# Third sweep of a Chebyshev graph layer: loads of two blocks, pairs by two columns, fewer changes between kinds of products

## The chip, the cores and the metric

One NeuronCore of a Trainium2 chip runs the whole program. The metric is the time of one execution on the device in microseconds, median of several. TensorE is the matrix engine (PE in the rows), VectorE is DVE, ScalarE is ACT, GpSimd is POOL, SyncE is SP; SP issues the loads.

## What is computed

Cut from the reference; N = 8192, 64 features, `adj` is an 8192 x 8192 f32 matrix, stored dense.

```python
T_prev = x
out = T_prev @ weights[0]
T_curr = L_tilde @ x                       # L_tilde is adj
out = out + T_curr @ weights[1]
for k in range(2, 4):
    T_next = 2.0 * (L_tilde @ T_curr) - T_prev
    out = out + T_next @ weights[k]
    T_prev, T_curr = (T_curr, T_next)
x = _layernorm(x + out + bias)
Ax = adj @ x                               # second layer
outer = 0.01 * jnp.sum(x * Ax, axis=1, keepdims=True)
x = _layernorm(x + (1.0 - 0.1 * x - outer))
```

So four products with the same 256 MB matrix stand one behind another, and each needs the whole result of the one before.

## The kernel before

The matrix is cut into 16 x 16 blocks of 512 x 512 (1 MB each). Block (r, c) multiplies the columns' vector part c into the rows' part r. The kernel reads the blocks in three sweeps: down, up, and down again. Since a row of blocks is finished as soon as its last block is done, a sweep can do lower-triangle blocks of one product and upper-triangle blocks of another at the same time, so that four products need 634 block loads and not 1024. The third sweep (rows 2 to 15, `down3_rows`) does these kinds of blocks:

- a *split* block (`multiply_split`, L798): two products at once in an exact split of f32 into two reduced-precision parts. ScalarE rounds half a block into `a_high` (L620), VectorE subtracts the rounded half from the block and writes `a_low` over it in the ring (L1033), TensorE multiplies three times for each of 4 tiles (L818, L820, L822): 12 matmuls of 512 columns. `a_high` has room for 4 halves, so the rounding and the subtraction can be two blocks ahead of TensorE at most.
- the *diagonal* block of the row (`multiply_plain`, L834), kept in its buffer for a second product once the row's result y is known ("again", L834 as well).
- a *pair* (`multiply_pair`, L847): two blocks of the same column c and rows 2j and 2j+1 (or of one group) in plain f32 in both halves of the array, for the last product, which needs y of column c.

Row r of the third sweep has split blocks (r, 0) to (r, r-1) and the diagonal. In between stand the pairs that the y of earlier rows has made possible (`yielded`): "early" ones behind the second split block, "late" ones around the last split block. At the row's head its predecessor is finished: `turn_at=1` (behind the row's first item TensorE turns the sums, L891), `post_at=1` (VectorE normalises: `post`, nine operations from L1110 to L1080, of which two belong to the row before that), `again_at` (TensorE does the diagonal block's second product), `carry_at` (its sums are gathered). VectorE's program has the normalising behind the second half of the row's second item, so a split block that is third in the row is subtracted only behind it. Behind row 15 comes the closing part: pairs of rows 8, 9 and 12 to 15, column 15, and rows 10 and 11 alone, with the finishing of each group of rows.

A ring of 12 buffers of 1 MB takes the blocks (`a_ring`, SLOTS). `plan` writes the order of everything by hand: it walks the list of uses with its own costs (SPLIT_US, PLAIN_US, PAIR_US, LOAD_US), gives each block the buffer that is free first, and puts the load into SP's program behind waits for the last use of the buffers that it takes. Where two blocks are twins (`together`, `by_two`: same row, neighbouring columns) and a pair of buffers 2k and 2k+1 is free in time, one load brings both (2 MB). Twins stand in the first sweep only. SP issues the loads in the order of the plan and waits for the buffers of each in turn (L593 for two blocks, L604 for one).

Order of rows 13 to 15 of the third sweep before (S is a split block, Y(c) a pair of column c, D the diagonal): `S0 S1 Y(11) Y(11) [again] S2 ... S11 Y(12) S12 Y(12) D`, then `S0 S1 Y(12) Y(12) [again] S2 ... S12 Y(13) S13 Y(13) D`, then `S0 S1 Y(13) Y(13) [again] S2 ... S13 Y(14) Y(14) S14 Y(14) Y(14) D`.

## Time and profile before

| | |
|---|---|
| median of 3 runs | 1667.17 us (1665.58 to 1668.93) |
| profiled execution, its own time | 1668.51 us |
| its span, first to last instruction | 1666.7 us |
| mean granted TensorE clock | 0.994 |
| TensorE busy | 1628.1 us, 98% |
| VectorE busy | 1073.0 us, 64% |
| ScalarE busy | 821.2 us, 49% |
| GpSimd busy | 134.2 us, 8% |
| read from HBM | 664.96 MB, 400 GB/s over the span |
| loads | 383 of 1 MB, 124 of 2 MB, 2 of 512 KB, 2 of x |

The shares are means over stages with different limits, so the stages have to be read apart. A matmul's record overlaps with the next one's; the pace is the distance between starts. "Idle before" in a row names the time in which the engine had nothing to do and what ended it. The first sweep lasts until some 585 us, the second until 1020, the third until 1570, the closing part until the end.

### The profile page before, as it was taken

The numbers are of one execution on the slowest core, as the hardware profiler recorded it, in microseconds if no ns is written. First come the engines' busy times: TensorE is split into PE (matmuls) and PEld (weight loads), VectorE is DVE, ScalarE is ACT, GpSimd is POOL, SyncE is SP. The second block draws the span as 40 slices with busy tenths as digits, with TensorE's granted clock in tenths as the row PEclk, the third lists the DMA queues.
The fourth block names the chain that finished last, engine by engine and source line by source line (L and its number), as shares of the span: only waits on it lengthen the run. The fifth ranks groups of instructions, "written<-read, shape, count | busy, mean of one in ns | idle before, by whom it ended". The sixth has DMA issues, their size and how long they took to land.

```text
span 1666.7 us, 18532 instructions
## 1 busy us (share of the span) xinstructions
PE 1628.1 (98%) x7380; PEld 1037.5 (62%) x7380; DVE 1073.0 (64%) x1142; ACT 821.2 (49%) x879; POOL 134.2 (8%) x135
## 2 busy tenths in 40 slices
PE   8999999999999999999999999999999999999986
PEld 5444455565766777688888886556555665676432
DVE  1123334555767787788988987866666766777257
ACT  1112233444656665677777775544444554555111
POOL 0100000000011123000000000211111111000000
PEclk8999999999999999999999999999999999999999
DMA  9999999999999999999999996999999999999997
GB/s 394 411 421 429 427 429 427 427 428 426 428 427 427 426 372 363 353 356 375 375 378 376 375 380 265 408 402 412 410 422 421 421 421 421 421 421 421 421 422 299
DMA packets 76165, 668.26 MB, mean 401 GB/s; under 512 B 8496, under 2 KB 10672, under 8 KB 10928
## 3 DMA queue, kind: packets, MB, share of 16 engines
q1 hardware_dynamic: 73744, 664.96, 97.8%
q10 hardware_dynamic: 2336, 2.13, 0.4%
q8 instruction: 58, 0.95, 0.2%
q14 instruction: 27, 0.22, 0.0%
HBM read 664.96 MB, written 2.10 MB: 400 GB/s over the span
## 4 chain that ended last, share of the span: by engine, by line
PE 86%; DMA 11%; DVE 2%; ACT 1%; issue 0%; SPq 0%; DVEq 0%
PE acc L818 18%; PE acc L820 18%; PE acc L822 17%; PE acc L834 12%; DMA a_ring<-a_blocks 11%; PE spare L847 6%; PE side L847 3%; PE side L834 2%; PE spare L945 2%; PE spare L818 1%; DVE a_low L1033 1%; PE spare L822 1%; PE spare L820 1%; PE turned L891 1%; PE turned L847 1%; PE spare L834 1%
## 5 line engine op out<-in xcount | busy, mean ns | idle before, releaser
L1033 DVE TENSOR_TENSOR a_low<-a_ring,a_high 128x1024 fp32r<-128x1024 f32 x718 | 881.2, 1257 | 228.8 <-ACT a_high L620 214.9
L620 ACT ACTIVATE a_high<-a_ring 128x1024 fp32r<-128x1024 f32 x718 | 743.9, 1057 | 338.7 <-PE acc L822 226.1
L818 PE MATMUL acc<-a_high,operand 128*128 128x512 f32 x1320 | 524.9, 398 | 4.9 <-DVE a_low L1033 4.9
L820 PE MATMUL acc<-a_low,operand 128*128 128x512 f32 x1320 | 515.6, 391 | 0.0
L822 PE MATMUL acc<-a_high,operand 128*128 128x512 f32 x1320 | 515.0, 390 | 0.0
L834 PE MATMUL acc<-a_ring,raw 128*64 128x512 f32 x676 | 308.2, 603 | 3.8 <-DMA a_ring<-a_blocks 3.8
L834 PE MATMUL side<-a_ring,raw 128*64 128x512 f32 x656 | 305.9, 604 | 0.0
L818 PEld LDWEIGHTS acc<-a_high,operand 128*128 128x128 f32 x1320 | 248.3, 188 | 88.4 <-issue 20.3
L822 PEld LDWEIGHTS acc<-a_high,operand 128*128 128x128 f32 x1320 | 248.3, 188 | 53.6
L820 PEld LDWEIGHTS acc<-a_low,operand 128*128 128x128 f32 x1320 | 248.3, 188 | 48.8
L834 PEld LDWEIGHTS acc<-a_ring,raw 128*64 128x64 f32 x676 | 85.0, 137 | 151.9 <-issue 145.4
L847 PE MATMUL spare<-a_ring,raw 128*64 128x512 f32 x464 | 109.4, 598 | 1.9 <-DMA a_ring<-a_blocks 1.9
L1044 DVE TENSOR_TENSOR turn_in<-turn_in,side 64x512 f32<-64x512 f32 x29 | 20.0, 690 | 131.0 <-ACT turn_in L628 130.9
L628 ACT ACTIVATE turn_in<-acc 64x512 f32<-64x512 f32 (+1 forms) x43 | 25.5, 593 | 147.0 <-PE side L834 140.7
L834 PEld LDWEIGHTS side<-a_ring,raw 128*64 128x64 f32 x656 | 84.2, 137 | 13.6 <-issue 13.6
L772 POOL CAST operand<-raw 128x256 fp32r<-128x256 f32 x15 | 15.3, 1018 | 785.3 <-DVE raw L1080 785.3
L847 PEld LDWEIGHTS spare<-a_ring,raw 128*64 128x64 f32 x464 | 32.2, 136 | 61.5 <-issue 61.4
L660 ACT ACTIVATE stat<-stat,eps 128x4 f32<-128x4 f32 (+1 forms) x25 | 7.5, 298 | 104.4 <-DVE stat L1071 104.4
L847 PE MATMUL side<-a_ring,raw 128*64 128x512 f32 x208 | 50.8, 597 | 5.7 <-DMA a_ring<-a_blocks 5.7
L641 ACT ACTIVATE turn_in<-side 64x512 f32<-64x512 f32 x30 | 17.7, 590 | 78.2 <-PE side L834 77.8
L818 PE MATMUL spare<-a_high,operand 128*128 128x512 f32 x116 | 47.2, 407 | 4.3 <-DVE a_low L1033 4.3
L945 PEld LDWEIGHTS spare<-w_x,a_ring 64*128 64x128 f32 x256 | 31.6, 192 | 25.8 <-issue 25.8
(102 smaller groups left out, 810.4 us busy)
## 6 DMA issues: line engine op xcount, KB each, us to landing
a_ring<-a_blocks SPq DMA_DIRECT2D x383, 1024.0 KB, 9.9
a_ring<-a_blocks SPq DMA_DIRECT2D x124, 2048.0 KB, 17.0
a_ring<-x_halves SPq DMA_DIRECT2D x2, 1024.0 KB, 13.1
out<-total ACTq DMA_DIRECT2D x7, 256.0 KB, 9.5
a_ring<-a_blocks SPq DMA_DIRECT2D x2, 512.0 KB, 16.5
out<-total ACTq DMA_DIRECT2D x2, 128.0 KB, 1.7
sq<-weights SPq DMA_DIRECT2D x2, 64.0 KB, 3.0
bias_all<-bias ACTq DMA_DIRECT2D x1, 32.0 KB, 3.4
```

The source lines that it names most:

```text
L620: act.activation(a_high[:, n % HALVES, :], a_ring[:, b.slot, part], ACT.Copy).then_inc(s_high, 1)
L628: act.activation(turn_in[part, row.sums.place, :], bank_of(row.sweep, row.r)[part], ACT.Copy).then_inc(s_turn_a, 1)
L641: act.activation(turn_in[part, row.again_turn % 2, :], side[low, side_of(row), :], ACT.Copy).then_inc(s_again_a, 1)
L818: nc.tensor.matmul(bank, rounded, a_high[:, n % HALVES, part], start=first and t == 0, stop=False, skip_group_check=True)
L820: nc.tensor.matmul(bank, rounded, a_low[:, b.slot, t * wide:(t + 1) * wide], start=False, stop=False, skip_group_check=True)
L822: last = nc.tensor.matmul(bank, rest, a_high[:, n % HALVES, part], start=False, stop=False, skip_group_check=True)
L834: last = nc.tensor.matmul(to, source[:, t, :], a_ring[:, b.slot, t * wide:(t + 1) * wide], start=first and t < 2, stop=False, skip_group_c ...
L847: last = nc.tensor.matmul(group_bank(one.r // 2, (low, high)[k]), raw[:, one.c, t, :], a_ring[:, one.slot, t * wide:(t + 1) * wide], start ...
L891: last = nc.tensor.transpose(turned[:, bank, t, :], turn_in[:, turn % 2, t * P:(t + 1) * P], unit[:])
L945: last = nc.tensor.matmul(x_bank(n)[:, t, :], a_ring[part, block.slot, at:at + P], w_x[part, 2 * k:2 * k + 2].rearrange("f k g -> f (k g)" ...
L1033: nc.vector.tensor_tensor(a_low[:, b.slot, part], a_ring[:, b.slot, part], a_high[:, n % HALVES, :], ALU.subtract).then_inc(s_low, 1)
L1044: nc.vector.tensor_tensor(turn_in[low, place, :], turn_in[low, place, :], late, ALU.add).then_inc(s_turn_d, 1)
```

## The change

It marks split blocks of the third sweep as twins (two neighbouring columns, `by_two`, the diagonal with the last one in odd rows); pairs from column 8 on are made for two columns at a time (`column_pairs`), whose blocks are twins too; in rows up to 8 all new pairs are late; rows 9, 11 and 13 get no new pairs; the early pairs stand behind the first item and not the second; the product "again" stands behind the third split block where a row has no early pairs. In the closing part blocks are twins as well. The order of rows 13 to 15 is now: `S0 Y(10) Y(11) Y(10) Y(11) [again] S1 ... S12 D`, then `S0 S1 S2 [again] S3 ... S13 Y(12) Y(13) Y(12) Y(13) D`, then `S0 Y(12) Y(13) Y(12) Y(13) [again] S1 ... S14 Y(14) Y(14) Y(14) Y(14) D`. Rows 6, 7, 8, 9, 10 and 12 begin with three split blocks like row 14, rows 5 and 11 with early pairs like row 13.

```diff
--- before.py
+++ after.py
@@ -37,7 +37,13 @@
 
 AGAINS = 13, 15, 14, 12
 
+LATE_TO = 9
+
+MERGED_FROM = 8
+
 ALONE = 10, 11
+
+BY_TWO_FROM = 8
 
 SPLIT_US, PLAIN_US, PAIR_US, X_US, LOAD_US, MARGIN_US = 2.8, 1.8, 3.5, 0.9, 2.45, 10.0
 
@@ -193,6 +199,14 @@
 
     low, high = sorted((2 * j, 2 * j + 1), key=half_of)
     return Pair(Block(low, c, "y"), Block(high, c, "y"))
+
+
+def column_pairs(j, c):
+
+    one, other = pair(j, c), pair(j, c + 1)
+    for a, b in zip(one.halves, other.halves):
+        together(a[0], b[0])
+    return [one, other]
 
 
 def lone_pair(j):
@@ -253,6 +267,7 @@
 
 def down3_rows(nb, first_pair):
 
+
     def lower(r):
         return [Block(r, c, "split") for c in range(r)]
 
@@ -267,14 +282,28 @@
     rows[1].carry_at, rows[2].carry_at = 5, 4
     waiting = yielded(3)
     for r in range(5, nb):
-        new = yielded(r - 1)
-        n_late = len(new) if r == nb - 1 else len(new) // 2
+
+        last = diagonal(r)
+        before = by_two(lower(r) + ([last] if r % 2 else []))[:r]
+        if r - 1 < BY_TWO_FROM or r == nb - 1:
+            new = yielded(r - 1)
+            n_late = len(new) if r == nb - 1 or r < LATE_TO else len(new) // 2
+        elif r % 2:
+            new, n_late = [], 0
+        else:
+            new = [b for j in range(4) if r - 2 >= 2 * j + 2 for b in column_pairs(j, r - 2)]
+            new += [lone_pair(2)] if r - 2 <= 7 < r else []
+            n_late = len(new) // 4 * 2
         late, early = new[:n_late], waiting
         waiting = new[n_late:]
-        before = lower(r)
-        items = before[:2] + early + before[2:r - 1] + late[0::2] + before[r - 1:] + late[1::2] + [diagonal(r)]
-        row = Row(DOWN3, r, items, rows[-1], turn_at=1, post_at=1, again_at=items.index(before[2]))
-        row.carry_at = items.index(before[4]) + 1
+        if r % 2 or r - 1 < BY_TWO_FROM:
+            items = before[:1] + early + before[1:r - 1] + (before[r - 1:] + late if r >= MERGED_FROM else
+                                                            late[0::2] + before[r - 1:] + late[1::2]) + [last]
+        else:
+            items = before[:1] + early + before[1:] + late + [last]
+        again = 1 if len(early) >= 3 else 2 if early else 3
+        row = Row(DOWN3, r, items, rows[-1], turn_at=1, post_at=1, again_at=items.index(before[again]))
+        row.carry_at = items.index(before[again + 1]) + 1
         rows.append(row)
     return rows
 
@@ -287,10 +316,11 @@
     p.opening = [Block(r, c, "plain") for r, c in ((1, 1), (0, 0), (1, 0))]
     p.pairs = [Pair(p.opening[1], p.opening[2]), Pair(Block(0, 1, "y"), p.opening[0])]
     p.down3 = down3_rows(nb, p.pairs[1])
-    p.closing = [pair(4, c) for c in range(10, nb)]
+    p.closing = column_pairs(4, 10) + column_pairs(4, 12) + [pair(4, c) for c in range(14, nb)]
     p.closing[5:5] = [pair(j, nb - 1) for j in range(4)] + [lone_pair(6)]
-    p.closing += [lone_pair(4), pair(6, 14), pair(6, 15)]
-    p.closing += [Block(r, c, "plain") for r in ALONE for c in range(12, nb)]
+    p.closing += [lone_pair(4)] + column_pairs(6, 14)
+    p.closing += by_two([Block(r, c, "plain") for r in ALONE for c in range(12, nb)][:-2])
+    p.closing += [Block(ALONE[-1], c, "plain") for c in (nb - 2, nb - 1)]
     p.closing[-1].by_halves = True
     p.finishes = [Finish((2 * j, 2 * j + 1)) for j in range(nb // 2) if 2 * j not in ALONE] + [Finish((r,)) for r in ALONE]
     for f in p.finishes:
```

TensorE at the head of row 14, before: the last three matmuls of the split block (14, 1), two early pairs (L847), the product again (L834), and the first matmul of (14, 2). The turning (L891) stands 12 rows above.

```order
L818 MATMUL acc<-a_high,operand 128x512
L820 MATMUL acc<-a_low,operand 128x512
L822 MATMUL acc<-a_high,operand 128x512
L847 MATMUL side<-a_ring,raw 64x512 x8
L847 MATMUL turned<-a_ring,raw 64x512 x8
L834 MATMUL acc<-a_ring,raw 64x512
L834 MATMUL side<-a_ring,raw 64x512
L834 MATMUL acc<-a_ring,raw 64x512
L834 MATMUL side<-a_ring,raw 64x512
L818 MATMUL acc<-a_high,operand 128x512
```

The same place now: the last three matmuls of (14, 2), the product again, and the first of (14, 3). The turning (now L921) stands 24 rows above, two whole split blocks.

```order
L848 MATMUL acc<-a_high,operand 128x512
L850 MATMUL acc<-a_low,operand 128x512
L852 MATMUL acc<-a_high,operand 128x512
L864 MATMUL acc<-a_ring,raw 64x512
L864 MATMUL side<-a_ring,raw 64x512
L864 MATMUL acc<-a_ring,raw 64x512
L864 MATMUL side<-a_ring,raw 64x512
L848 MATMUL acc<-a_high,operand 128x512
```

The pairs are gone from the head of the row, and a third split block stands ahead of the product.

VectorE at the same place, now: the sums of row 13 gathered (L1074), the second half of (14, 1), the normalising (L1140 to L1110, L1158 and L1160 of the row before), then the halves of (14, 2) to (14, 4).

```order
L1074 TENSOR_TENSOR turn_in<-turn_in,side 64x512
L1063 TENSOR_TENSOR a_low<-a_ring,a_high 128x1024
L1140 TENSOR_TENSOR h<-total,turned 128x256
L1094 TENSOR_REDUCE stat<-h 128x4
L1096 SCALAR_TENSOR_TENSOR h<-stat,h 128x256
L1099 TENSOR_TENSOR sq<-h 128x256
L1101 TENSOR_REDUCE stat<-sq 128x4
L1158 TENSOR_TENSOR sq<-raw,turned 128x256
L1160 TENSOR_REDUCE dots<-sq 128x4
L1106 RECIPROCAL stat<-stat 128x4
L1110 TENSOR_TENSOR raw<-h,stat 128x256
L1063 TENSOR_TENSOR a_low<-a_ring,a_high 128x1024 x6
```

VectorE's operations and their order are those of before at this place; what moved is what TensorE has beside them.

SP's loads that are issued while TensorE is in row 14 and at the head of row 15, before (128x2048 is a load of one block for each partition, 128x4096 of two; `s_split`, `s_plain` and `s_again` tell of the use that frees the buffer):

```order
L604 DMA a_ring<-a_blocks 128x2048 [waits s_split] x11
L604 DMA a_ring<-a_blocks 128x2048 [waits s_plain] x2
L604 DMA a_ring<-a_blocks 128x2048 [waits s_split]
L604 DMA a_ring<-a_blocks 128x2048 [waits s_plain] x2
L604 DMA a_ring<-a_blocks 128x2048 [waits s_split] x2
L604 DMA a_ring<-a_blocks 128x2048 [waits s_plain] x4
```

and now:

```order
L628 DMA a_ring<-a_blocks 128x4096 [waits s_again,s_split]
L628 DMA a_ring<-a_blocks 128x4096 [waits s_split] x4
L634 DMA a_ring<-a_blocks 128x2048 [waits s_split] x2
L628 DMA a_ring<-a_blocks 128x4096 [waits s_split]
L634 DMA a_ring<-a_blocks 128x2048 [waits s_plain] x8
L634 DMA a_ring<-a_blocks 128x2048 [waits s_split]
L628 DMA a_ring<-a_blocks 128x4096 [waits s_plain] x3
```

Most loads in the split run are of two blocks; the load in the fourth row waits for the last two split blocks of row 14 and brings (4, 12) and (4, 13), and the eight behind it, one block each, wait for the pairs that follow. In all there are 177 loads of two blocks instead of 124, 53 more: 38 up to that place and 15 behind it.

## Rows read from the trace of the kernel before

**Rows 1.** The page: the span, and the GB/s line in 40 slices.

```profile
span 1666.7 us, 18532 instructions
GB/s 394 411 421 429 427 429 427 427 428 426 428 427 427 426 372 363 353 356 375 375 378 376 375 380 265 408 402 412 410 422 421 421 421 421 421 421 421 421 422 299
```

**Rows 2.** Table by stretches; columns as in its first row here, x counts instructions.

```profile
core 0: us, PE busy (x) PEld busy (x) DVE busy (x) ACT busy (x) POOL busy (x), PEclk, DMA share, GB/s
1042.00:1574.00 532.00, 532.00 (x2362) 326.42 (x2362) 347.82 (x373) 255.72 (x269) 50.66 (x39) 1.00 1.01 417
1574.00:1660.00 86.00, 70.20 (x324) 25.36 (x320) 51.36 (x109) 8.66 (x19) 0.40 (x1) 1.00 0.95 394
```

**Rows 3.** DMA issues at 960:1000, 590:620, 1210:1300, 1400:1500, 1472:1657.3; last number: median lead.

```profile
a_ring<-a_blocks SPq DMA_DIRECT2D x15, 1024.0 KB, 4.9
...
a_ring<-a_blocks SPq DMA_DIRECT2D x6, 2048.0 KB, 7.4
...
a_ring<-a_blocks SPq DMA_DIRECT2D x37, 1024.0 KB, 12.3
...
a_ring<-a_blocks SPq DMA_DIRECT2D x41, 1024.0 KB, 16.9
...
a_ring<-a_blocks SPq DMA_DIRECT2D x65, 1024.0 KB, 17.8
```

**Rows 4.** DMA view, load queue: 200 to 500 us (then its issues), and 1200 to 1600 us.

```profile
q1 hardware_dynamic: 8792, 128.06, 100.4%
a_ring<-a_blocks SPq DMA_DIRECT2D x59, 2048.0 KB, 20.0
...
q1 hardware_dynamic: 23093, 168.15, 101.1%
```

**Rows 5.** Timeline of TensorE, row 13; last row: chain of waits, a pair.

```profile
1405.96 0.59 PE L834 MATMUL side<-a_ring,raw 128*64 128x512 f32 x1
...
1406.39 0.59 PE L834 MATMUL side<-a_ring,raw 128*64 128x512 f32 x1
...
1406.92 0.50 PE L818 MATMUL acc<-a_high,operand 128*128 128x512 f32 x1
1407.26 0.40 PE L820 MATMUL acc<-a_low,operand 128*128 128x512 f32 x1
...
1434.38 3.65 PE L847 MATMUL spare<-a_ring,raw 128*64 128x512 f32 x16
...
1255.46 3.43 PE turned L847 x16
```

**Rows 6.** Timeline at the head of row 14: first TensorE, then VectorE.

```profile
1449.46 0.49 PE L818 MATMUL acc<-a_high,operand 128*128 128x512 f32 x1
...
1452.10 0.39 PE L822 MATMUL acc<-a_high,operand 128*128 128x512 f32 x1
...
1449.74 0.42 DVE L1110 TENSOR_TENSOR h<-total,turned 128x256 f32<-128x256 f32 x1 [0.62 <-PE turned L891]
...
1453.17 0.43 DVE L1080 TENSOR_TENSOR raw<-h,stat 128x256 f32<-128x256 f32 x1
1453.96 1.23 DVE L1033 TENSOR_TENSOR a_low<-a_ring,a_high 128x1024 fp32r<-128x1024 f32 x1 [0.37 <-ACT a_high L620]
```

**Rows 7.** Timeline at a row's head in the second sweep: VectorE, then TensorE.

```profile
695.66 0.42 DVE L1054 TENSOR_TENSOR operand<-raw,operand 128x256 fp32r<-128x256 f32 x1 [0.15 <-ACT operand L655]
696.61 3.50 DVE L1033 TENSOR_TENSOR a_low<-a_ring,a_high 128x1024 fp32r<-128x1024 f32 x3 [0.52 <-ACT a_high L620]
...
697.10 0.39 PE L822 MATMUL acc<-a_high,operand 128*128 128x512 f32 x1
697.89 0.50 PE L818 MATMUL acc<-a_high,operand 128*128 128x512 f32 x1 [0.40 <-DVE a_low L1033]
```

**Rows 8.** Timelines: TensorE at row 15's start and end, a load's issue, the last landing's wait.

```profile
1503.17 0.20 PE L878 MATMUL acc<-zero 128*128 128x64 bf16 x1
...
1569.61 3.60 PE L847 MATMUL acc<-a_ring,raw 128*64 128x512 f32 x16
...
1472.40 0.33 SPq L604 DMA_DIRECT2D a_ring<-a_blocks  x1
...
1657.30 1.08 PE L834 MATMUL spare<-a_ring,raw 128*64 128x512 f32 x4 [0.29 <-DMA a_ring<-a_blocks]
```

## The prediction

> **What bounds the kernel now.** I read the page first. Its span is 1666.7 us; TensorE is shown busy for 98% of it, and the GB/s line tells stages apart: some 427 in the first sweep, 377 in the second, 421 in most of the third, with a dip at 1020 to 1040 us [rows 1]. The table by stretches then shows that in the third sweep, from 1042 to 1574 us, TensorE is busy for all 532 us and the DMA engines too, at full clock; from 1574 to 1660 us TensorE is busy for 70.2 of 86 us [rows 2]. So the TensorE never waits for a block until the closing part, and there it waits for loads.
>
> Which of the two sets the end is told by the **lead**, the time from the issue of a load to its landing. A load is issued when TensorE has freed its buffer, one of twelve, so the lead is the time by which loads are queued ahead. Where TensorE bounds, as in the second sweep, the lead is at its floor: 4.9 us for a load of 1 MB, 7.4 us for one of 2 MB [rows 3]. In the third sweep it grows: 12.3 us at 1210 to 1300, 16.9 at 1400 to 1500, 17.8 after 1472 us [rows 3]. The load queue is never short of free buffers there, and moves 168.15 MB in 400 us, 2.49 us a block of 1.049 MB [rows 4]. The end is the last landing, at 1657.3 us, and 9.4 us of tail behind it [rows 8]. TensorE's surplus lies in the lead: it can be late by about 10 us at the end of row 14 (17.8 less 7.4) before the loads are late too, for blocks taken in the same order.
>
> **What the change does, term by term.**
>
> *Loads of two.* 177 loads of two blocks instead of 124, so 53 more, 38 of them ahead of the block that I use below and 15 behind it. In the first sweep 128.06 MB of loads of two take 300 us, 2.46 us a block against 2.49 [rows 4]. 106 blocks x 0.034 us = 3.6 us less DMA time, 1.0 us of it behind that block. Bounds: 0, if buffers aren't free, and 3.6 us.
>
> *Fewer changes of kind.* Ten split blocks in a row take 27.46 us from first matmul to the pair that follows, 2.72 each and some 0.2 for both ends; the first matmul after a change takes 0.34 us instead of 0.227, the last plain one 0.52 instead of 0.43, the last split one some 0.09 more: 0.30 us a change there and back [rows 5]. Rows 8 to 14 have one run of split blocks fewer each, row 5 one more: 6 x 0.30 = 1.8 us less TensorE work ahead of row 15.
>
> *Pairs moved.* A pair of two blocks takes 3.43 us [rows 5]. By the start of row 15 the changed kernel has not yet done two pairs, those of rows 4 to 7 with column 12: 6.9 us that come after instead of before, and nothing in the sum of work.
>
> *The cover that goes.* This is the term that decides. At the head of each row VectorE normalises the row just finished: it starts at 1449.74, 0.3 us behind the end of the turning on TensorE, and ends at 1453.60 [rows 6]. Only then does it subtract for the row's third split block, since its program has that behind the normalising. Before, TensorE has work for that time: the second split block, two early pairs and the product with the just finished row (8 to 12 us in all). In the changed kernel rows 6, 7, 8, 9, 10, 12 and 14 have no early pairs, and the product stands behind the third split block (see the order of row 14). TensorE then has only the second split block, from 1449.46 to where a third could start, 1452.33 (its last matmul at 1452.10 and 0.227 us) [rows 6]. The third can start at 1453.60 and 1.23 us for the subtraction [rows 6] and some 0.1 us: 1454.93. So TensorE stands still for 2.6 us. The second sweep shows the same wait in small: there VectorE has three operations in that place, until 696.08, and the third block starts 0.79 us behind the matmul before it instead of 0.227, a stall of 0.56 us [rows 7]. Seven rows x 2.6 = 18.2 us. Bounds: the 0.56 us of that nearest row, 3.9 us in all, if VectorE could start earlier; and 3.3 us, 23 us in all, with the 0.5 us that VectorE waits there for ScalarE's rounding [rows 7]. I take 2.6, since all its parts are of this stage. In rows 11, 13 and 15 four pairs stand at that place (13.7 us), and nothing is lost.
>
> Here the Trainium skill speaks against the change: Perfetto Trace Analysis, section Optimization Strategy, says that where the most-contended engine changes over time, interleaving the regimes may improve performance, and this change takes interleaving out. By that rule the sum would be a loss, by the loads of two alone a gain of 3.6 us; the trace agrees with the rule as far as the mixed order before has no wait of TensorE in 532 us.
>
> *What it does to the loads.* TensorE starts row 15 at 1503.2 us before [rows 8]. Now: + 18.2 - 1.8 - 6.9 = 1512.7. Ahead of that stand the diagonal block (1.8) and four pairs (13.8), so the last split block of row 14 ends at 1497.1. There the load of two into its buffers is issued (the row `[waits s_split]` alone ahead of the eight single loads, below); its second block is the 569th, with 65 behind it. At the floor it lands at 1497.1 + 7.4 = 1504.5. Before, the 569th block is issued at 1472.40 and lands 17.8 us later, at 1490.2 [rows 3, 8]. So the loads are **14.3 us behind** where they were: TensorE's lateness has eaten the whole lead, as the ring of twelve lets loads get no further ahead. From there TensorE has pairs (1.72 us a block) for 14 us twice, the loads flow without a gap to the end as before, and the 65 blocks take as long as before less 1.0 us. 14.3 - 1.0 = 13.3 us. TensorE itself would be through row 15 at 1569.6 + 18.2 - 2.1 = 1585.7 [rows 8] and has 70.2 us of work after 1574 and the 4.4 us before that [rows 2], 1660.3: ahead of the last landing, at 1670.6, so the loads set the end. The tail is unchanged.
>
> **Sum:** + 13.3 us on the profiled execution's 1668.5 (span 1666.7), that is 1681.8; that execution stands 1.3 us over the median of the runs, 1667.2, so the median comes to 1680.5. A difference of 0.2% (3.3 us) is about what a measurement of this kernel can tell from none.
>
> **Rivals.**
> 1. *The stalls are not there* (VectorE gets by, or the order holds TensorE busy). Then the last split block of row 14 ends at 1478.9, its load lands at 1487.6 or so, as the loads of two bring it (1490.2 - 2.6), and only their gain is left: 3.6 us, 1663.6. It decides as long as the seven together stay under 1487.6 - 1478.9 - 7.4 = 1.3 us. For it: the lead of 17.8 us. Against it: VectorE's 3.86 us against the one block of cover [rows 6], and the stall of 0.56 us that a far shorter piece leaves [rows 7]. Chance 0.11.
> 2. *The lead absorbs most of the stalls*: the loads flow on although TensorE is 16.4 us late, since some singles or earlier buffers are free. With the 10 us of spare lead used in full, 16.4 - 10.4 = 6 us late, less 3.6: + 2.4, 1669.6. Against it: the order is one in which 18 blocks of row 14's end and row 15's head are bunched behind 26 split ones. Chance 0.10; where this is a little kinder, it gives no change.
> 3. *The ring runs dry in the bunches.* Two bunches of pairs take 18 blocks in 34.3 us, in which 14 arrive, so they need 4 blocks landed ahead, and each pair now needs two loads of two. If only half of that is there, TensorE waits 2 x 2.46 = 4.9 us in each of the three bunches, and as it is what frees buffers, up to 10 of those 14.7 us come on top: 1690. For it: a buffer counts as free only with its neighbour. Against it: with TensorE late some 8 blocks are landed. Chance 0.08.
> 4. *The loads stay single, as the planner has its own rule for two*: then even rival 1 gives nothing. The order shows loads of two, so the chance is 0.01.
>
> The forecast has 0.70. Its own range: stalls of 2.0 to 3.2 us (+/- 4.2 us) and 2 us for the floor of the loads, 1674 to 1687. To hold 8 in 10 it is widened to the second rival and half way into the third: 1668 to 1688. Faster by over 0.2%: rival 1 in most, 0.10. Within 0.2%: what is left of it and the kinder part of rival 2, 0.10. Slower: 0.80.
>
> **What would show it.** In the profile of the changed kernel: seven idle times of TensorE of some 2.6 us in front of a split block's first matmul, put down to VectorE's subtraction, and none in rows 11, 13 and 15; the lead of the loads near its floor in the split runs up to row 14 (some 5 to 9 us where it was 17); a GB/s line under 421 from 1200 to 1500 us; TensorE waiting for loads in the closing as before; the last landing some 13 us later and the tail the same. No such idle times, or a lead that still grows beyond 12 us, would make it wrong.

## The result and the profile after

| | before | after |
|---|---|---|
| median | 1667.47 us (1665.58 to 1668.93, 4 runs) | 1689.11 us (1686.79 to 1689.95, 4 runs) |
| span of the profiled execution | 1666.7 us | 1688.1 us |
| mean granted TensorE clock | 0.994 | 0.989 |
| last landing of a load | 1657.3 us | 1675.1 us |
| span behind the last landing | 9.4 us | 13.0 us |

The changed kernel is slower: ratio 1.0127, 95% interval 1.0115 to 1.0139, so 21.6 us. The prediction had the sign and 13.3 us of it; the time lies 8.6 us above the 1680.5 predicted and 1.1 us above its range.

In the profiled executions the last landing is 17.8 us later, where 13.3 was predicted, and the tail is 3.6 us longer, where nothing was predicted. These two differences, 4.5 and 3.6 us, are all of what the predicted span (1680.0) lacks.

The page of the changed kernel, with its span, its GB/s line, and the group of the first matmul of each split tile (the last number is idle time before it and what ended it):

```profile
span 1688.1 us, 18532 instructions
GB/s 394 407 421 428 428 428 427 428 426 428 427 428 427 416 379 357 346 364 371 380 371 380 378 379 268 411 393 387 380 346 396 417 401 425 412 418 426 424 423 288
L848 PE MATMUL acc<-a_high,operand 128*128 128x512 f32 x1320 | 526.2, 399 | 21.8 <-DVE a_low L1063 21.8
```

In the third sweep the line of the kernel before stood at 421 or 422 from some 1210 us on [rows 1]; now it falls to 346 and stays under 421, but for one slice, until some 1520 us. TensorE waits 21.8 us for VectorE's subtraction in this group, over the whole program; in the same group of the kernel before it is 4.9 us.

The same table by stretches as [rows 2]:

```profile
core 0: us, PE busy (x) PEld busy (x) DVE busy (x) ACT busy (x) POOL busy (x), PEclk, DMA share, GB/s
1100.00:1200.00 100.00, 93.12 (x410) 56.78 (x409) 64.04 (x73) 45.43 (x49) 12.54 (x9) 1.00 0.97 383
1200.00:1300.00 100.00, 95.03 (x411) 58.13 (x411) 58.88 (x62) 44.20 (x46) 8.34 (x6) 0.97 0.94 373
1300.00:1400.00 100.00, 97.69 (x432) 63.08 (x430) 65.62 (x68) 50.93 (x52) 5.71 (x6) 0.98 0.98 410
1400.00:1500.00 100.00, 97.70 (x436) 67.34 (x433) 73.02 (x74) 57.44 (x58) 5.71 (x6) 1.00 1.00 419
1500.00:1600.00 100.00, 98.06 (x446) 53.42 (x444) 44.56 (x50) 33.84 (x35) 1.53 (x3) 1.00 1.01 423
```

TensorE was busy for all of the time from 1042 to 1574 us before [rows 2]; now it stands still for part of each stretch. And one thing is there that the prediction did not have: PEclk, the granted clock, is 0.97 and 0.98 of full speed in two stretches.

The head of row 14, that of [rows 6], in the timeline: TensorE, then VectorE.

```profile
1464.19 0.39 PE L852 MATMUL acc<-a_high,operand 128*128 128x512 f32 x1
1466.89 0.50 PE L848 MATMUL acc<-a_high,operand 128*128 128x512 f32 x1 [2.30 <-DVE a_low L1063]
...
1465.27 0.43 DVE L1110 TENSOR_TENSOR raw<-h,stat 128x256 f32<-128x256 f32 x1
1465.61 5.57 DVE L1063 TENSOR_TENSOR a_low<-a_ring,a_high 128x1024 fp32r<-128x1024 f32 x4
```

The last matmul of the second split block starts at 1464.19, the first of the third at 1466.89, 2.70 us later in place of 0.227: a **stall of some 2.45 us**. In it VectorE ends the normalising and subtracts. There are seven such places, rows 6 to 10, 12 and 14 (2.45 us in six, 2.82 in row 10), and none in rows 11, 13 and 15.

Behind three of the seven (rows 9, 10 and 12) the matmuls themselves are slow. Row 9, TensorE:

```profile
1223.28 0.39 PE L852 MATMUL acc<-a_high,operand 128*128 128x512 f32 x1
1225.97 0.59 PE L848 MATMUL acc<-a_high,operand 128*128 128x512 f32 x1 [2.31 <-DVE a_low L1063]
1226.36 0.63 PE L850 MATMUL acc<-a_low,operand 128*128 128x512 f32 x1
1226.79 0.63 PE L852 MATMUL acc<-a_high,operand 128*128 128x512 f32 x1
...
1229.35 0.54 PE L852 MATMUL acc<-a_high,operand 128*128 128x512 f32 x1
1229.73 0.39 PE L848 MATMUL acc<-a_high,operand 128*128 128x512 f32 x1
```

The starts are 0.43 us apart instead of 0.227: 512 columns at the lower of the two levels, 1.2 GHz. TensorE had been at 2.4 GHz and then stood for 2.45 us. It costs 1.6 us in row 9, and with rows 10 and 12 some 5 us. Which rows it strikes differs between executions: in the profile of experiment 3, with the same order in the third sweep, it is rows 9, 10 and 14, in that of experiment 10 rows 6, 9, 10 and 14. The Trainium skill's Perfetto Trace Analysis, section Matmul Optimizations, says that the matmul engine "dynamically scales power based on utilization, so it's important that matmuls execute back-to-back in batches"; the rows of rows 9, 10 and 12 agree, at 0.43 us a matmul, and those of rows 6, 7, 8 and 14 show the same stall without it.

The end of row 14's split run, row 15's start, and the load of two issued there (the DMA view's last number is its lead):

```profile
1501.92 13.95 PE L877 MATMUL spare<-a_ring,raw 128*64 128x512 f32 x64
...
1517.52 0.20 PE L908 MATMUL acc<-zero 128*128 128x64 bf16 x1
...
1502.07 0.33 SPq L628 DMA_DIRECT2D a_ring<-a_blocks  x1
...
a_ring<-a_blocks SPq DMA_DIRECT2D x1, 2048.0 KB, 8.2
```

It lands at 1510.3, where the prediction put the 569th block at 1490.2 in the kernel before, by the median lead [rows 3, 8]; that block's own landing there is at 1490.4.

The end of the closing part, TensorE, then a VectorE and a ScalarE row:

```profile
1653.44 5.07 PE L877 MATMUL side<-a_ring,raw 128*64 128x512 f32 x16 [4.82 <-DMA a_ring<-a_blocks]
1658.43 0.66 PE L921 MATMUL turned<-unit,turn_in 128*128 128x128 f32 x4
...
1673.83 0.66 PE L921 MATMUL turned<-unit,turn_in 128*128 128x128 f32 x4 [1.84 <-ACT turn_in L678]
1674.41 5.37 PE L864 MATMUL spare<-a_ring,raw 128*64 128x512 f32 x24
1680.48 0.65 PE L921 MATMUL turned<-unit,turn_in 128*128 128x128 f32 x4 [0.70 <-ACT turn_in L678]
...
1659.12 0.75 DVE L1174 TENSOR_TENSOR sq<-raw,turned 128x256 f32<-128x256 f32 x2 [1.65 <-PE turned L921]
...
1673.18 0.60 ACT L678 ACTIVATE turn_in<-acc 128x512 f32<-128x512 f32 x1 [1.52 <-DVE total L1110]
```

One pair now waits 4.82 us for both of its loads of two, and the turning for rows 8 and 9 (1658.43) stands behind it. So that turning comes 16.7 us ahead of the last landing; in the kernel before it starts at 1633.63, 23.6 us ahead:

```profile
1633.63 0.66 PE L891 MATMUL turned<-unit,turn_in 128*128 128x128 f32 x4
```

From there two groups of VectorE's finishing, some 6.9 us each, lead to the copy at 1673.18 that TensorE waits for. The last 24 matmuls stand behind the turning at 1673.83, 1.3 us ahead of the last landing, whatever has landed by then; before, the last 4 waited for the last landing alone [rows 8].

### The profile page after: what moved, and what is told of

Same layout as the page of the kernel before. It is cut to its first block, busy times and chain, and to the rows that moved or that the text cites. A ratio compares the mean times of both kernels' runs of the same rounds, so it can differ in the third digit from the quotient of the medians.

```text
span 1688.1 us, 18532 instructions
## 1 busy us (share of the span) xinstructions
PE 1632.7 (97%) x7380; PEld 1042.2 (62%) x7380; DVE 1070.8 (63%) x1142; ACT 822.8 (49%) x879; POOL 129.0 (8%) x135
## 4 chain that ended last, share of the span: by engine, by line
PE 85%; DMA 9%; DVE 4%; ACT 1%; issue 1%; DVEq 0%; SPq 0%; ACTq 0%
PE acc L848 18%; PE acc L850 17%; PE acc L852 17%; PE acc L864 13%; DMA a_ring<-a_blocks 9%; PE spare L877 6%; PE side L877 3%; PE spare L975 2%; DVE a_low L1063 2%; PE side L864 1%; PE turned L921 1%; PE spare L848 1%; PE spare L852 1%; PE spare L850 1%; PE turned L877 1%; PE spare L864 1%
## 5 line engine op out<-in xcount | busy, mean ns | idle before, releaser
L848 PE MATMUL acc<-a_high,operand 128*128 128x512 f32 x1320 | 526.2, 399 | 21.8 <-DVE a_low L1063 21.8
L1074 DVE TENSOR_TENSOR turn_in<-turn_in,side 64x512 f32<-64x512 f32 x29 | 20.0, 690 | 158.2 <-ACT turn_in L658 158.1
L658 ACT ACTIVATE turn_in<-acc 64x512 f32<-64x512 f32 (+1 forms) x43 | 25.5, 593 | 174.9 <-PE side L864 168.6
## 6 DMA issues: line engine op xcount, KB each, us to landing
a_ring<-a_blocks SPq DMA_DIRECT2D x177, 2048.0 KB, 15.8
```

Of the source, the lines that this page charges most:

```text
L658: act.activation(turn_in[part, row.sums.place, :], bank_of(row.sweep, row.r)[part], ACT.Copy).then_inc(s_turn_a, 1)
L848: nc.tensor.matmul(bank, rounded, a_high[:, n % HALVES, part], start=first and t == 0, stop=False, skip_group_check=True)
L1074: nc.vector.tensor_tensor(turn_in[low, place, :], turn_in[low, place, :], late, ALU.add).then_inc(s_turn_d, 1)
```

## The experiments

The ratios are to the kernel before, with a 95% interval. "Span" is that of the profiled execution. Where two changed versions are compared, each interval has 0.0009 to 0.0017 to either side, so the difference of two is known to 2 to 4 us.

**1. Normalise one item later where there are no early pairs** (the changed kernel):

```diff
-        row = Row(DOWN3, r, items, rows[-1], turn_at=1, post_at=1, again_at=items.index(before[again]))
+        row = Row(DOWN3, r, items, rows[-1], turn_at=1, post_at=1 if early else 2, again_at=items.index(before[again]))
```

> The changed kernel, with VectorE's normalising one split block later in the rows that begin with three split blocks (post_at 2 instead of 1). Theory 1, the uncovered normalising costs the time: the seven stalls of 2.45 us shrink to some 0.9 us, and with them go the three stretches at the lower clock behind a stall (5 us in all); TensorE starts row 15 about 16 us earlier, the loads' lead grows again, and only the closing part's 3.6 us and little else stays: 1668 to 1673 us. Rival, the bunching of pairs behind long split runs with a ring of 12 costs it: the stalls go but TensorE or the loads wait elsewhere, 1684 to 1689 us.

Measured: 1672.00 us, 1.0026 (1.0016 to 1.0035). TensorE at the head of row 6:

```profile
1112.14 0.39 PE L852 MATMUL acc<-a_high,operand 128*128 128x512 f32 x1
1112.88 0.64 PE L864 MATMUL acc<-a_ring,raw 128*64 128x512 f32 x1 [0.35 <-DVE raw L1110]
```

The third split block no longer waits; the product behind it waits for the normalised y, 0.35 us. The granted clock is full from 213 to 1572 us. So the seven stalls, with the lower clock that comes behind them, are worth 17.1 us of the 21.6, by the medians: the profiled execution here is the fastest of its ten, 1667.78 us.

**2. Fill the stalls** (the changed kernel; 40 products with zeros ahead of the third split block of the seven rows, which add nothing to the sums):

```diff
+                    if row.sweep == DOWN3 and k == 2 and all(b.kind == "split" for b in row.items[:3]) and row.r >= 5:
+                        for _ in range(FILLERS):
+                            nc.tensor.matmul(bank_of(row.sweep, row.r)[:, 0:P], zero[:], zero[:], start=False, stop=False,
+                                             skip_group_check=True)
                     if k < len(row.items):
                         multiply(row, k)
```

> The changed kernel, with 40 products of zeros (some 2.2 us at full clock, they add 0 to the row's sums) on TensorE ahead of the third split block of the seven rows, where it stands still otherwise. The wait for VectorE stays as long as it is. Theory, the lower clock in rows 9, 10 and 12 comes from the idle time: the granted clock stays at full speed between 1100 and 1500 us, 5 us less, 1684 us. Rival, the clock falls for another reason (the changes between kinds, or chance of the run): the lower clock still shows behind some row heads and the time stays at 1688 to 1690 us.

Measured: 1684.75 us, 1.0105 (1.009 to 1.012), 4.4 us less than the change. Its table by stretches:

```profile
1100.00:1500.00 400.00, 399.29 (x1984) 259.97 (x1984) 261.38 (x277) 197.72 (x205) 32.34 (x27) 1.00 0.99 402
```

TensorE's own work still starts some 2.45 us late in each row, but the clock is 1.00 in all of the stretch, where the changed kernel has 0.99, and row 15 starts at 1512.6 us and not at 1517.5, with the third sweep's begin 0.3 us earlier. So the lower clock is a cost of its own, 4.6 us on TensorE. What reaches the end is less certain. In this profile the last landing is 5.1 us earlier than in the changed kernel, but its end only 1.7, as the closing part has more of the lower clock: its last 24 matmuls take 7.07 us and not 5.37. It is the slowest of the four executions (1688.20; the others 1684.38 to 1685.04).

**3. The changed kernel with the closing part of before:**

```diff
-    p.closing = column_pairs(4, 10) + column_pairs(4, 12) + [pair(4, c) for c in range(14, nb)]
+    p.closing = [pair(4, c) for c in range(10, nb)]
...
-    p.closing += [lone_pair(4)] + column_pairs(6, 14)
-    p.closing += by_two([Block(r, c, "plain") for r in ALONE for c in range(12, nb)][:-2])
-    p.closing += [Block(ALONE[-1], c, "plain") for c in (nb - 2, nb - 1)]
+    p.closing += [lone_pair(4), pair(6, 14), pair(6, 15)]
+    p.closing += [Block(r, c, "plain") for r in ALONE for c in range(12, nb)]
```

> The changed kernel with the closing part of before (no pairs by two columns and no loads of two there). Theory, the closing part's pairs by two columns hold up the turning of rows 8 and 9, and VectorE's finishing of four groups behind it ends 13.0 us behind the last landing instead of 9.4: the tail goes back to 9.4 us, 3 to 4 us less, 1685.5 us. Rival, the tail is long because TensorE comes late out of row 15: no difference over 1 us.

The order of the closing part's products is the same with either list; only which blocks share a load differs.

Measured: 1684.92 us, 1.011 (1.0093 to 1.0126), 4.2 us less by the medians, which alone is not clear of the noise; span 1682.9.

```profile
1673.45 1.08 PE L863 MATMUL spare<-a_ring,raw 128*64 128x512 f32 x4 [0.22 <-DMA a_ring<-a_blocks]
1675.22 0.66 PE L920 MATMUL turned<-unit,turn_in 128*128 128x128 f32 x4 [0.70 <-ACT turn_in L677]
```

The tail behind the last landing is 9.5 us again. The landing itself is 1.7 us earlier than in the changed kernel, which says nothing of the edit, as the third sweep of this profile begins 2.7 us earlier, at 1018.1 and not 1020.8. The turning for rows 8 and 9 is at 1649.41, 24.0 us ahead of the last landing.

**4. The same with all third-sweep loads single:**

```diff
-        before = by_two(lower(r) + ([last] if r % 2 else []))[:r]
+        before = lower(r)
...
-    for a, b in zip(one.halves, other.halves):
-        together(a[0], b[0])
```

and the closing part of experiment 3.

> The order of the changed kernel in the third sweep, with every load of it a single block (closing part of before as in the kernel above). Theory, TensorE's lateness sets the time and loads of two are a small gain and a higher floor of the lead: within 3 us of the kernel with only the closing of before, 1684 to 1688 us. Rival, buffers that must be free in twos starve the loads: 8 us or more faster than that kernel, with a lead that grows again from 1200 us on.

Measured: 1687.24 us, 1.0114 (1.0099 to 1.0129), beside 1.011 (1.0093 to 1.0126) of experiment 3: the intervals overlap, so what the loads of two give in this order can't be told from nothing.

**5. Four stalls in the kernel before** (early pairs and the product behind the third split block in rows 12 to 15):

```diff
-        items = before[:2] + early + before[2:r - 1] + late[0::2] + before[r - 1:] + late[1::2] + [diagonal(r)]
-        row = Row(DOWN3, r, items, rows[-1], turn_at=1, post_at=1, again_at=items.index(before[2]))
+        at = 3 if r >= 12 else 2
+        items = before[:at] + early + before[at:r - 1] + late[0::2] + before[r - 1:] + late[1::2] + [diagonal(r)]
+        row = Row(DOWN3, r, items, rows[-1], turn_at=1, post_at=1, again_at=items.index(before[at]))
```

> The kernel before, with the early pairs and the second diagonal product of rows 12 to 15 behind the third split block instead of the second: the same uncovered normalising in four rows, nothing else moved. Theory, a stall of TensorE costs nothing as long as the loads' lead has room: four stalls of 2.45 us are 9.8 us, the lead has 10.4 us above its floor, so 1667 to 1669 us (some more where the clock falls behind a stall). Rival, each stall costs its own length: 1677 us.

Measured: 1679.51 us, 1.0071 (1.0055 to 1.0086), 12.0 us more. The stalls are 2.45 us each and three of the four have the lower clock behind them, so TensorE is 14.8 us late at the end of row 15. The last landing is only 5.1 us later than before, at 1662.4 us, so the loads did absorb the lateness as the theory said; the end is nevertheless 15.8 us behind it. TensorE there:

```profile
1654.21 1.94 PE L835 MATMUL spare<-a_ring,raw 128*64 128x512 f32 x8 [0.28 <-DMA a_ring<-a_blocks]
1661.80 1.12 PE L892 MATMUL turned<-unit,turn_in 128*128 128x128 f32 x4 [5.65 <-ACT turn_in L649]
```

TensorE waits 5.65 us for ScalarE's copy, which stands behind VectorE's finishing. The theory failed: it looks as if a second chain, not the loads, sets this end. Experiment 13 tests it.

**6. Such stalls in all rows from 5 on** (the same edit with `r >= 5`, eleven rows):

> The same in all eleven rows 5 to 15 of the kernel before: 27 us of stalls, the first of them where the lead is 8 to 10 us. Theory: what is over the room in the lead reaches the end, 27 - 10 = 17 us, and 3 to 6 us for the lower clock behind some stalls: 1684 to 1691 us. Rival, bunched pairs were the cost in the changed kernel and not the stalls: below 1675 us, since nothing is bunched here.

Measured: 1702.33 us, 1.0208 (1.0194 to 1.0222), 34.8 us more, 3.2 us for each of the eleven stalls. The group of the page, and TensorE in the closing part:

```profile
L819 PE MATMUL acc<-a_high,operand 128*128 128x512 f32 x1320 | 529.4, 401 | 30.7 <-DVE a_low L1034 30.6
...
1681.86 1.12 PE L892 MATMUL turned<-unit,turn_in 128*128 128x128 f32 x4 [5.66 <-ACT turn_in L649]
```

Five of the stalls have the lower clock behind them. Ten stalls of 2.45 us, one of 2.8 and five times some 1.55 us of lower clock make TensorE about 35.0 us late. The last landing (1682.8) is only 25.5 us later than before, so the loads absorb some 9.5 us, as in experiment 5 and as expected. But the end is 15.4 us behind it, behind the same wait for ScalarE's copy, 5.66 us, and the span is 31.5 us longer (this profile is of the fastest of the four executions). The theory had the loads right and the end wrong.

**7. Both undone** (the changed kernel with the edits of 1 and 3):

> The changed kernel with both undone: the normalising one split block later in rows without early pairs, and the closing part of before. Theory, these two terms are all of the loss, and what stays of the change is its gain by loads of two and fewer changes of kind: 4 us under the kernel with the first alone, so 1665 to 1668 us, level with before or up to 2 us faster. Rival, a further loss hides: 1670 us or more.

Measured: 1668.90 us, 1.0005 (0.9996 to 1.0014). The rest of the change, its loads of two in the split runs, pairs by two columns and fewer changes of kind, gives nothing that can be measured: a gain of more than 0.7 us is outside the interval. From experiment 1 to this one the closing part alone changes, 3.1 us and intervals that do not meet.

**8. The kernel before with the change's closing part** (the edit of 3 reversed):

> The kernel before with only the closing part of the change (pairs by two columns and loads of two there). Theory, the long tail comes from the closing part itself and not from a late TensorE: 3 to 4 us slower, 1671 us, with the last stretch behind the last landing 13 us instead of 9.4. Rival, the tail is long because TensorE comes late: no difference over 1 us.

Measured: 1671.54 us, 1.0023 (1.0014 to 1.0032): 4.0 us more, clear of the noise, and close to what the other direction gave. The last landing is at 1656.4 us, 0.9 earlier, the span 1670.8: the tail is 14.4 us. In it the last 24 matmuls run for the most part at the lower clock, 7.07 us and not 5.37 as in the changed kernel:

```profile
1655.41 7.07 PE L843 MATMUL spare<-a_ring,raw 128*64 128x512 f32 x24
```

**9. The kernel before with nothing but loads of two:**

```diff
-        before = lower(r)
+        before = by_two(lower(r))
```

> The kernel before with nothing but its third-sweep split blocks marked as twins: the order of the blocks is unchanged, 162 loads of two instead of 124. Theory (the loads bound the end of the kernel before, and a load of two costs less time than two single ones): 38 x 2 blocks x 0.034 us = 2.6 us less, about 1665. Rival (buffers come free in twos, which costs as much as the loads give, or TensorE's own chain is as long): 1667.5, no change.

Measured: 1668.89 us, 1.001 (1.000 to 1.0019). The rival held: no gain, and the expected 2.6 us are outside the interval.

```profile
1200.00:1300.00 100.00, 100.00 (x449) 60.30 (x447) 60.85 (x71) 43.58 (x47) 7.22 (x9) 1.00 0.99 406
1300.00:1400.00 100.00, 100.00 (x446) 62.91 (x444) 64.17 (x68) 49.96 (x52) 3.06 (x6) 1.00 1.01 423
1400.00:1500.00 100.00, 98.88 (x437) 65.22 (x435) 65.10 (x62) 53.61 (x54) 1.53 (x3) 1.00 1.01 424
```

While they flow the loads are faster, 423 and 424 GB/s instead of 421. In the stretch ahead of it, where the lead is still small, they move 406 instead of 421: 1.5 MB less, which is 3.6 us of loads. That this is because buffers have to come free in twos fits, but no run separates it.

**10 to 12. One reduction taken out of the closing chain** (`kept_sum`, 0.69 us in each finishing step, done once for all rows), in the changed kernel (10), in the one before (11), and with the loads of two of 9 (12):

```diff
-                dve.wait_ge(s_kept, nb)
-                nc.vector.tensor_reduce(out=sums, in_=total[:, rows], op=ALU.add, axis=AX_X)
...
             finish(p.down3[-1])
+            dve.wait_ge(s_kept, nb)
+            nc.vector.tensor_reduce(out=kept_sum[:], in_=total[:], op=ALU.add, axis=AX_X)
```

> The changed kernel with one reduction of VectorE's closing chain (the sums kept for each row, some 0.7 us in each of the finishing steps) done once for all rows ahead of the chain, where VectorE is idle. Theory (in the changed kernel VectorE's closing chain, from the turning for rows 0 and 1 on, sets the end): seven or eight steps of 0.7 us less, up to the point where the last landings take over, so 3.7 to 5.5 us less than 1689.1: 1684 to 1685.5. Rival (the last landing sets the end, as the prediction had it): no more than 1 us less, 1688 to 1689.

> The same edit in the kernel before. There the loads' last landing and VectorE's chain end within a few us of each other. Theory (the loads bound it): only the last step's own 0.7 us, 1666.5 to 1667. Rival (VectorE's chain bounds it too): 3.7 us or more, 1663.8.

> The kernel before with both: twins in the third sweep's split blocks and the one reduction ahead of the closing chain. If loads and VectorE's chain tie at the end, neither edit alone gives its whole and both together do: 1663 to 1665, faster than both kernels. If the twins cost what they give, 1666.5 as with the second edit alone.

Measured: 1690.04 us (1.013, 1.0116 to 1.0144), 1667.94 (0.9998, 0.9989 to 1.0007) and 1669.58 (1.001, 1.0002 to 1.0019). No version beats the kernel before. In the kernel before the expected 3.7 us of the rival are excluded, so there VectorE's chain does not set the end; the gain of both edits together (12) failed to come. The 3.7 to 5.5 us expected in the changed kernel failed to come as well. Its rows with the shorter chain:

```profile
1656.18 5.21 PE L877 MATMUL side<-a_ring,raw 128*64 128x512 f32 x16 [6.39 <-DMA a_ring<-a_blocks]
...
1675.76 0.66 PE L921 MATMUL turned<-unit,turn_in 128*128 128x128 f32 x4 [0.88 <-ACT turn_in L678]
```

The wait for the copy is shorter, 0.88 instead of 1.84 us, but the pair still waits for its loads of two, now 6.39 us. The end hangs on loads and VectorE one behind the other: the pair's loads, the turning behind it, two groups of finishing, the copy, the last 24 matmuls. Only one of the reductions lies in that stretch, that of the second group; the first group's is done while VectorE waits for the turning. From the pair's start to the end the profile has 33.9 us instead of 34.7, so it gave some 0.8 us. The pair itself starts 2.7 us later than in the changed kernel's profile: its third sweep begins 1.1 us later, and four stalls have the lower clock behind them instead of three. So this pair of runs can neither show nor exclude a gain of that size.

**13. Experiment 5 with that reduction taken out:**

> The kernel before with the four stalls of rows 12 to 15, and the reduction of the kept sums taken out of VectorE's closing chain. With four stalls alone the last landing was at 1662.4 us and the end 15.8 us behind it. Theory (there VectorE's chain of seven steps sets the end, not the loads): some 0.7 us less in each step until the loads take over at 1662.4 + 9.4 = 1671.8 of span, so 3.5 to 5.5 us less than 1679.5: 1674 to 1676. Rival (TensorE's own order or the loads set that end): within 1 us of 1679.5.

Measured: 1673.76 us, 1.0037 (1.0024 to 1.005), 5.7 us less than experiment 5.

```profile
1656.40 0.66 PE L892 MATMUL turned<-unit,turn_in 128*128 128x128 f32 x4 [1.78 <-ACT turn_in L649]
```

The wait of 5.65 us is 1.78, and the lower clock stands again behind three of the four stalls (rows 13 to 15). The last landing is at 1661.4, 1.0 us earlier than in experiment 5, and row 8 already starts 1.4 us earlier, so that is not from the edit. The tail is 11.0 us instead of 15.8: there lies the gain. Where TensorE is late and the loads are not, VectorE's closing chain sets the end: shown.

**14. Experiments 2 and 3 together:** the changed kernel, its seven stalls filled and its closing part that of before.

> The changed kernel with its seven stalls, but with 40 products with zeros in each (they add nothing to the sums) and with the closing part of the kernel before. Theory (the prediction's stalls and lead were right, and the lower clock behind them and the closing part's loads of two are what it missed, and the two add up): 1689.1 - 4.4 - 4.2 = 1680.5, 1679.5 to 1682, which is the predicted time. Rival (the two overlap, since either end hides the other): 1684, no better than with one of them.

Measured: 1682.94 us, 1.0095 (1.0078 to 1.0112); span 1681.1.

```profile
1497.10 13.95 PE L878 MATMUL spare<-a_ring,raw 128*64 128x512 f32 x64
1512.71 0.20 PE L909 MATMUL acc<-zero 128*128 128x64 bf16 x1
...
1671.67 1.08 PE L865 MATMUL spare<-a_ring,raw 128*64 128x512 f32 x4 [0.28 <-DMA a_ring<-a_blocks]
1673.44 0.66 PE L922 MATMUL turned<-unit,turn_in 128*128 128x128 f32 x4 [0.70 <-ACT turn_in L679]
```

The split run of row 14 ends at 1497.10 us and row 15 starts at 1512.7, as the prediction had both; the last landing is at 1671.6 (predicted 1670.6), the tail 9.5. The median lies 6.2 us under the change's, between the sum of the two (8.6) and one alone (4.4). By the intervals of the ratios it isn't told from either. In the profiles the working comes out: the load of two into row 14's last buffers has a lead of 8.4 us and not 7.4, and the span is 1681.1 where 1680.0 was predicted.

## Why the prediction was wrong

**The step that failed.** "The tail is unchanged", with the loads alone setting the end: 3.6 of the 8.1 us by which the predicted span is short. It holds with the closing part of before (9.5 us in experiments 3 and 14), not with the change's (13.0, and 14.4 in experiment 8). The prediction read the closing part for TensorE's and the loads' time and costed its loads of two as a gain only. It compared the loads' end with TensorE's and never with VectorE's chain. A pair whose blocks come in two loads of two can't start before both have landed, 4.82 us of waiting; the products behind are bunched, and VectorE's and ScalarE's finishing, which the pairs before ran beside, comes behind them: the turning for rows 8 and 9 stands 16.7 us ahead of the last landing instead of 23.6. Experiments 3 and 8 price it at 4.2 and 4.0 us, and 1 with 7 at 3.1; of them 8 and the last are clear of the noise.

**The term that was missing.** The lower clock behind a stall was put at nothing, without a reason. It is some 5 us on TensorE in the profile of the change, and 4.4 us of the time by experiment 2. The prediction bounded the stall by a row of 0.56 us at full clock [rows 7]. The trace of the kernel before holds longer waits of the same kind, in the first sweep:

```profile
211.63 0.50 PE L818 MATMUL acc<-a_high,operand 128*128 128x512 f32 x1 [1.87 <-DVE a_low L1033]
...
213.16 0.63 PE L822 MATMUL acc<-a_high,operand 128*128 128x512 f32 x1
213.59 0.63 PE L818 MATMUL acc<-a_high,operand 128*128 128x512 f32 x1
```

TensorE waits 1.87 us for VectorE's subtraction, and from 212.7 to 215.7 us its matmuls are 0.43 us apart. A wait of 1.93 us at 255.75 has the same behind it, one of 1.39 us at 329.66 has not. So the cost could have been priced ahead, at some 1.7 us for a stall that is struck.

The rest, step by step:

- *The cover that goes* was the right term, in the seven rows named and no others. 2.45 us each instead of 2.6 (2.82 in row 10), 17.5 us instead of 18.2. Experiment 1 confirms it as what makes the change slow, though it takes the lower clock away with it.
- *What it does to the loads.* With the clock kept up, the split run's end and row 15's start are as predicted to 0.1 us (experiment 14). In the change both are 4.8 us later: the lower clock, with its row's product, 5.0, the second sweep 0.4, the shorter stalls -0.7. The floor of the lead of a load of two is 8.2 there and not 7.4. So the 569th block lands at 1510.3 instead of 1504.5, and the last at 1675.1 instead of 1670.6. Between the two the loads take 164.8 us, 1.3 less than the prediction had. The lead itself was said to stay at 5 to 9 us up to row 14; it does not quite, being 12.1 us at 1400 to 1500, just at the 12 us that the prediction named as a sign of being wrong. It falls back to its floor by the load at 1502.07, so the sum does not change.
- *Loads of two*: 3.6 us of gain taken, the upper bound, of which the sum uses only the 1.0 us behind row 14. Experiments 7 and 9 exclude a gain of the whole size and fit 0, the other bound. That buffers have to come free in twos is the likely reason and not shown.
- *Fewer changes of kind* (1.8 us) and *pairs moved* (6.9 us) are in row 15's start, which came out; no run tells them apart.
- *Rivals.* The first (no stalls) is out by the trace, the second (the lead absorbs them) failed in the change and half held in experiment 5, where the loads do absorb and VectorE's chain takes over. The third (the ring runs dry in the bunches) is out: the 64 matmuls of four pairs at 1501.92 take 13.95 us without a wait. VectorE's closing chain should have been a rival: experiment 5 brings it to the end of the kernel before.
- *Sum.* Predicted 13.3. The medians put it at 21.6: stalls and clock 17.1 (experiment 1), the closing part 4.2 (3), the rest 1.4 (7), which together are 22.7, 1.1 over, within what the runs can tell. Experiment 14, with both of the missed terms undone, is 2.4 us over the forecast, 1.1 of it in the span; the rest is that the prediction took its profiled execution to stand 1.3 us over the median, and there it does not. That its row 15 starts within 0.1 us of the forecast is in part luck: the stalls are 0.7 us shorter, and as much comes in elsewhere.

Open: why some stalls of one length have the lower clock behind them and others not, as the rows that it strikes differ between executions; and how the 6.2 us of experiment 14 divide, since its two parts may share some 2 us.

## What to carry to other kernels

Before work is moved away from a place where another engine needs time, list what each piece covered, and write the dependent piece later rather than leave it uncovered: one number here (`post_at`) is worth 17 us. A lead in a queue is slack for the loads alone; ask what other chain ends near the same time, since taking the lead as slack for the whole kernel hides it. And cost merged loads at both ends: they land later for whoever needs the first half, which matters where the consumer waits for landings, as in this closing part. Last, look for a long wait anywhere in the trace of the kernel before and read what its neighbours cost; the first sweep had the price of the lower clock.

## What the runs showed of the hardware

A stall of 2.45 us of TensorE amid matmuls at 2.4 GHz was followed in three of seven cases by matmuls at 1.2 GHz, 0.43 us instead of 0.227 for 512 columns; it cost some 1.6 us each time. In experiments 5 and 6 it was three of four and five of eleven, in 10 four of seven, and the kernel before has it behind waits of 1.87 and 1.93 us. Forty small products with zeros in each stall kept the clock at 1.00 over all seven (experiments 2 and 14). In the closing part, behind the wait of 4.82 us, 16 matmuls took 5.07 us instead of 3.65.
